# Tokenizer and first recurrence of an eight-core transformer tower: constants in one load, depthwise and pointwise products by halves, work moved between engines

## Chip, cores and metric

One Trainium2 chip, eight NeuronCores. Each core runs the same program on 2 of the 16 images. The time is the device time in microseconds (us) of the slowest core, from launch to end.

## What is computed

The reference is a vision tower: a wavelet tokenizer and four layers (a recurrence with a GELU block, an attention with routed experts, an attention with soft experts, a causal attention with routed and shared experts), all in fp32. The change touches the tokenizer and the recurrence:

```
loc = dwconv(gelu(conv16x16(x)))                    # "pl": patch product
g   = gelu(dwconv(gelu(w1 @ wavelet(x))))           # "pg": wavelet product
h   = (1 - gate) * loc + gate * (w2 @ g + b2)       # gate = 0.5 * (tanh(alpha) + 1)
h   = relu(dwconv_f1(h)); h = relu(dwconv_f2(h)); h = dwconv_f3(loc + h)
t   = layernorm(h) over 192 channels, 49 tokens + class tokens
# dwconv = 3x3 depthwise convolution, then a 192x192 product with bias

# recurrence over time, per channel (w = decay, u = first):
no = max(o, u + k); y = (exp(o-no)*p + exp(u+k-no)*v) / (exp(o-no)*q + exp(u+k-no))
no2 = max(w + o, k); p, q, o = exp(w+o-no2)*p + exp(k-no2)*v, ..., no2
out = (sigmoid(r) * y) @ Wo
```

## The kernel before

**Layout.** The 192 channels lie in two halves of 96 partitions; a free row holds 98 values (7 x 7 positions x 2 images). The images img_a and img_b have a zero border, so a tap of a convolution is a shifted window.

**Loads (L1676 to L1702).** SyncE's queue (SP) issues them in this order: patches, haar, vec (the per-channel constants and taps, 96 rows of 464 bytes), ident (128 rows of 512), the two halves of pg_w1, the two of pl_w, the two of pw (all pointwise weights), and behind a wait for cleared tiles rows (bias rows, broadcast to 128 partitions), clsrow twice, live, mark, inb, wrouter, cmask, then w_kvro (recurrence weights), the GELU block's weights and those of the next layers. vec_loaded counts vec and ident, consts_loaded all eight from rows to cmask.

**Wavelet and patch product (L232 to L261).** VectorE adds and subtracts pairs of patches (L417), TensorE multiplies both with haar (L239), ScalarE (L337) and VectorE (L426) copy the results to bands, and TensorE forms pg's product in two parts (L248) and pl's in two parts (L258), each as its weights arrive. ScalarE applies GELU and writes the images (L329).

**A depthwise convolution** is split by channel half. Half 0 is VectorE's (conv, L393): nine instructions, even taps summed in one tile and odd ones in another (L403 for the first two, L405 for the other seven), then their sum (L408 or L411, signal dw_done). Half 1 is TensorE's (depthwise, L263): nine matmuls with diagonal matrices, evicted by ScalarE (L334 or L375, signal dw_ev). The diagonals are made of ident and the taps: for pg by VectorE (L423, nine instructions), for pl, f1 and f3 by GpSimd (L387, 27), for f2 by ScalarE (L342, nine).

**Pointwise products (pointwise, L275).** For each output half two matmuls, over input half 0 and then 1, behind a wait for both halves (convolved, L283), which also issues filler matmuls on an idle tile (stay_warm, L186; counts in WARM). The order on TensorE is pg's and pl's products, depthwise and pointwise pg, depthwise and pointwise pl, w2, then f1, f2, f3. VectorE makes the mixed image (L444), the clipped one (L461), and between them the small offsets and ln_shift (L451 to L455). ScalarE makes ln_scale from rows (L366) ahead of f1's relus (L370). After f3 VectorE adds its bias row (L468) and the statistics and normalization follow, while TensorE runs 19 fillers (L548) before the transposes (L552).

**Recurrence.** GpSimd forms w_mix from w_kvro (L621, L622: twelve instructions of 96x192). TensorE computes k, v, r (L644). ScalarE copies k (L655) and takes the exponentials (L658, L661). VectorE does the scans (L670, L690, L691) and all between, GpSimd the numerator (L630, L633). VectorE divides with one reciprocal (L701), multiplies each half (L704) and signals once; TensorE projects (L585, two products).

## Time and profile before

| | us |
|---|---|
| three runs, median (lowest to highest) | 239.06 (237.93 to 239.15) |
| the profiled execution, its own time | 240.32 |
| its span on the slowest core (core 7), shortest core | 238.4, 235.2 (core 0) |
| TensorE, VectorE, ScalarE, GpSimd busy in it | 220.6, 118.8, 97.7, 56.1 |

The profile is of one execution. All times in its views are counted from the first instruction of the core; PE is TensorE, DVE VectorE, ACT ScalarE, POOL GpSimd, SPq the queue of SyncE. A line number names the kernel's line that issued an instruction.

### The profile page before, as it was taken

The numbers are of one execution on the slowest core, as the hardware profiler recorded it, in microseconds if no ns is written. First come the engines' busy times: TensorE is split into PE (matmuls) and PEld (weight loads), VectorE is DVE, ScalarE is ACT, GpSimd is POOL, SyncE is SP. The second block draws the span as 40 slices with busy tenths as digits, with TensorE's granted clock in tenths as the row PEclk, the third lists the DMA queues.
The fourth block names the chain that finished last, engine by engine and source line by source line (L and its number), as shares of the span: only waits on it lengthen the run. The fifth ranks groups of instructions, "written<-read, shape, count | busy, mean of one in ns | idle before, by whom it ended". The sixth has DMA issues, their size and how long they took to land.

```text
span 238.4 us, 4702 instructions; the slowest of 8 cores (235.2 to 238.4 us)
## 1 busy us (share of the span) xinstructions
PE 220.6 (93%) x1895; PEld 170.5 (72%) x1895; DVE 118.8 (50%) x339; ACT 97.7 (41%) x192; POOL 56.1 (24%) x76
## 2 busy tenths in 40 slices
PE   7689899889999999999999989889999989899794
PEld 3478568366868699999675748785867668579693
DVE  1683874933396441221527349786062352554633
ACT  2613234446247550011344357776163405562113
POOL 5796790620000220029473400000000001000000
PEclk9999999999979999999999999999999999999998
DMA  5999999996300095299799167000000000000000
GB/s 100 246 244 217 343 307 337 337 328 233 102 0 3 19 355 158 65 264 292 217 235 288 37 160 290 0 0 3 0 0 1 4 0 3 0 0 3 0 3 13
DMA packets 9622, 31.03 MB, mean 130 GB/s; under 512 B 1744, under 2 KB 3100, under 8 KB 9248
## 3 DMA queue, kind: packets, MB, share of 16 engines
q1 hardware_dynamic: 9456, 30.14, 43.4%
q10 hardware_dynamic: 144, 0.59, 0.8%
q8 instruction: 15, 0.25, 0.4%
q14 instruction: 7, 0.06, 0.1%
HBM read 30.64 MB, written 0.08 MB: 129 GB/s over the span
## 4 chain that ended last, share of the span: by engine, by line
PE 72%; DVE 15%; DMA 4%; ACT 3%; issue 2%; SPq 1%; DVEq 0%; ACTq 0%
PE ps L1162 10%; PE ps L1209 7%; PE ps L186 7%; PE ps L1196 5%; PE ps L1428 5%; DMA early<-in_pl_w 4%; PE ps L1448 4%; PE ps L824 3%; PE ps L585 3%; PE ps L1417 2%; DVE early L405 2%; PE ps L1418 2%; PE ps L816 2%; PE ps L864 2%; PE ps L1385 2%
## 5 line engine op out<-in xcount | busy, mean ns | idle before, releaser
L186 PE MATMUL ps<-idle 128*128 128x512 bf16 x169 | 44.2, 391 | 1.3 <-POOL idle L1741 1.3
L186 PEld LDWEIGHTS ps<-idle 128*128 128x128 bf16 x169 | 16.7, 101 | 16.6 <-issue 2.5
L181 ACT ACT_TABLE_LOAD x21 | 26.9, 1283 | 1.1 <-PEq L1969 0.7
L1162 PE MATMUL ps<-xm,big_w 128*128 128x102 f32 (+1 forms) x192 | 23.4, 271 | 0.0
L1229 ACT ACTIVATE early<-ps 128x408 f32<-128x408 f32 (+2 forms) x18 | 7.6, 422 | 38.1 <-PE ps L1196 30.4
L1162 PEld LDWEIGHTS ps<-xm,big_w 128*128 128x128 f32 (+1 forms) x192 | 21.6, 182 | 1.1 <-ACT xm L520 0.3
L1288 DVE TENSOR_TENSOR ht<-early,ps 128x408 f32<-128x408 f32 (+2 forms) x18 | 8.5, 471 | 27.2 <-ACT early L1229 19.5
L1209 PE MATMUL ps<-big_w,ht 128*128 128x192 f32 (+1 forms) x96 | 18.4, 331 | 1.3 <-DVE ht L1288 1.3
L1209 PEld LDWEIGHTS ps<-big_w,ht 128*128 128x128 f32 (+1 forms) x96 | 15.3, 190 | 1.6 <-DVE ht L1288 1.6
L1767 POOL MEMSET early<- 128x384 f32 x1 | 0.4, 418 | 63.5 <-DVE xn L510 63.5
L387 POOL TENSOR_SCALAR early<-ident,vec 96x96 f32<-96x96 f32 x27 | 14.2, 543 | 3.7 <-DMA ident<-in_ident 3.7
L1512 POOL TENSOR_TENSOR soft_w_low<-big_w,soft_w_high 97x1536 fp32r<-97x1536 f32 x4 | 13.8, 3440 | 3.9 <-DVE early L1096 3.6
L515 ACT ACTIVATE std<-mv,eps 128x1 f32<-128x1 f32 x9 | 2.7, 295 | 23.4 <-DVE mv L484 23.4
L1417 PE MATMUL ps<-xw,dispatch_high 128*128 128x384 f32 x32 | 11.4, 356 | 0.8 <-issue 0.8
L1508 POOL CAST soft_w_high<-big_w 97x1536 fp32r<-97x1536 f32 x4 | 5.8, 1462 | 25.8 <-DMA big_w<-in_soft_w 21.1
L1196 PE MATMUL ps<-xm,big_w 64*128 64x102 f32 (+1 forms) x192 | 11.9, 270 | 0.0
L1196 PEld LDWEIGHTS ps<-xm,big_w 64*128 64x128 f32 (+1 forms) x192 | 10.5, 178 | 1.7 <-issue 1.6
L1418 PE MATMUL ps<-xw,dispatch_low 128*128 128x384 f32 x32 | 10.8, 337 | 0.0
L1621 DVE TENSOR_TENSOR xw<-ps,xw 64x768 fp32r<-64x768 f32 x8 | 7.6, 955 | 4.7 <-ACT xw L1546 4.6
L405 DVE SCALAR_TENSOR_TENSOR early<-early,vec 96x98 f32<-96x98 f32 x35 | 9.4, 334 | 0.0
...
L1448 PEld LDWEIGHTS ps<-big_w,ht 128*128 128x128 f32 x48 | 7.7, 190 | 2.3 <-DVE ht L1632 2.3
...
## 6 DMA issues: line engine op xcount, KB each, us to landing
big_w<-in_m_up SPq DMA_DIRECT2D x8, 768.0 KB, 18.9
...
```

The source lines that it names most:

```text
L181: act.activation(warm[:, c:c + 1], eps[:, :], fn)
L186: pe.matmul(ps[:, bank, :], idle[:, 0:128], idle, start=True, stop=True)
L387: ins = pool.tensor_scalar(diagonal[CONVS.index(name)][:, tap, :], ident[0:DH, 0:DH], w, None, ALU.mult)
L405: ins = v.scalar_tensor_tensor(to, x, w, to, ALU.mult, ALU.add)
L1162: m = pe.matmul(ps[0:rows_, 2 * (e % 2) + w, NT * m4:NT * m4 + NT], up[:, w, rows_ * m4:rows_ * m4 + rows_], tok(xm[:, 0, :])[:, :, 0:T], ...
L1196: m = pe.matmul(ps[0:rows_, 2 * (e % 2) + w, NT * m4:NT * m4 + NT], up[at, 2, rows_ * m4:rows_ * m4 + rows_], tok(xm[at, 1, :])[:, :, 0:T] ...
L1209: m = pe.matmul(ps[:, 4 + e % 2, 0:D], x[:, m4, :], down[:, m4, :], start=m4 == 0, stop=m4 == nc_ - 1)
L1417: pe.matmul(o, dt_hi[b][:, c0:c0 + 128], xw[q % 2][b][:, cols], start=True, stop=False)
L1418: m = pe.matmul(o, dt_lo[b][:, c0:c0 + 128], xw[q % 2][b][:, cols], start=False, stop=True)
L1428: m = pe.matmul(ps[64 * b:64 * b + 64, 6 + part, 0:384], ct[:, 2 * q + sc, TP * b:TP * b + TP], hid[2 * sc + b][:, 384 * part:384 * part + ...
L1448: m = pe.matmul(ps[:, 4, 0:D], ub[:, m6, :], soft_w[q][1][:, m6, :], start=m6 == 0, stop=m6 == 5)
L1512: pool.tensor_tensor(w1_lo[e], soft_w[e][0], w1_hi[e], ALU.subtract).then_inc(SS["w_split"], 1)
```

## The change

Constants ident, vec, live, inb, wrouter and cmask become one tile and one load of 128 rows of 1348 bytes, issued behind pg_w1's two halves; haar becomes the last 128 columns of patches. w_kvro goes ahead of rows, clsrow and mark. A nine-tap set of diagonals is one broadcast tensor_tensor, GpSimd makes those of f2 too. Tap 1 of each convolution goes to ScalarE. Pointwise products start with input half 1 as soon as that is evicted and wait for half 0 then. Depthwise pg stands between pl's two partial products. f3's bias becomes a matmul. w_mix is made by six instructions instead of twelve. In the recurrence ScalarE makes kf = k + first and er + 1, GpSimd makes eb, and the division goes by halves.

```diff
-    "start": 8, "haar": 6, "tokenizer": (3, 3, 3, 2, 3, 1),
+    "start": 8, "haar": 6, "tokenizer": (1, 1, 1, 1, 1, 1),
...
+        def make_diagonals(eng, name):
+            return eng.tensor_tensor(diagonal[CONVS.index(name)], ident[0:DH, 0:DH].unsqueeze(1).to_broadcast([DH, 9, DH]),
+                                     taps_of(name, 1).unsqueeze(2).to_broadcast([DH, 9, DH]), ALU.mult)
+        OUT_HALVES = [(0, 1), (1, 0), (1, 0), (0, 1), (1, 0)]
...
-            def pointwise(i):
+            def pointwise(i, conv=None):
                 _, src, bank = PW[i]
-                for oh in range(2):
-                    for k in range(2):
+                for k in (1, 0):
+                    if conv is not None:
+                        pe.wait_ge(S[("dw_done", "dw_ev")[k]], conv + 1)
+                    for oh in OUT_HALVES[i]:
                         m = pe.matmul(ps[0:DH, bank + oh, 0:NC], pw[:, i, k, oh * DH:oh * DH + DH], src[:, k, :],
-                                      start=k == 0, stop=k == 1)
-                    m.then_inc(S["pw_mm"], 1)
+                                      start=k == 1, stop=k == 0)
+                        if k == 0:
+                            m.then_inc(S["pw_mm"], 1)
...
+            patch_products(0)
...
             pe.wait_ge(S["conv_ev"], 2)
             depthwise("pg")
+            patch_products(1)
             pe.wait_ge(S["pw_loaded0"], 16)
-            convolved(0)
-            pointwise(0)
+            pointwise(0, 0)
+            stay_warm(pe, WARM["tokenizer"][0], 4)
...
+            pe.wait_ge(S["consts_loaded"], 16 * 4)
+            pe.matmul(ps[:, 5, 0:D], ident[:, :], row("f3_pwb"), start=True, stop=False)
+            pe.wait_ge(S["img_mixed"], 3)
             depthwise("f3")
...
         def tokenizer_act(act):
+            act.wait_ge(S["haar_mm"], 1)
+            act.activation(bands[:, 0, ...], ps[:, 2, 0:3 * NC], ACT.Copy).then_inc(S["haar_ev"], 1)
+            act.wait_ge(S["vec_loaded"], 16)
...
+            def begin_odd_taps(i):
+                if i > 0:
+                    act.wait_ge(S["dw_done"], i)
+                name = CONVS[i]
+                act.activation(spread(odd_taps), window(CONV[name][0], 0, 0, 1), ACT.Copy, scale=tap(name, 0, 1))\
+                    .then_inc(S["odd_begun"], 1)
...
         def tokenizer_pool(pool):
-            pool.wait_ge(S["vec_loaded"], 32)
-            for name in ("pl", "f1", "f3"):
+            pool.wait_ge(S["vec_loaded"], 16)
+            for name in ("pl", "f1", "f2", "f3"):
+                if name == "f2":
+                    pool.wait_ge(S["zeroed"], 4)
                 if name == "f3":
                     pool.wait_ge(S["dw_mm"], 1)
-                for tap in range(9):
...
+                make_diagonals(pool, name).then_inc(S["pool_diagonal"], 1)
...
-                for tap in range(9):
+                for t in (0, 2, 3, 4, 5, 6, 7, 8):
...
+                        if t == 3:
+                            v.wait_ge(S["odd_begun"], CONVS.index(name) + 1)
+                        ins = v.scalar_tensor_tensor(to, x, tap(name, 0, t), to, ALU.mult, ALU.add)
+                    link(ins, behind=0 if t in (0, 8) else 1)
...
-            link(v.tensor_tensor(h[:, :], ps[:, 5, 0:D], row("f3_pwb"), ALU.add))
-            statistics_dve(v, h[:, :])
+            statistics_dve(v, ps[:, 5, 0:D])
...
+                now = vec[:, :, VEC[m]:VEC[m] + 1].to_broadcast([DH, 2, D])
+                past = small[0:DH, 8:14].rearrange("p (h m) -> p h m", h=2)[:, :, i:i + 1].to_broadcast([DH, 2, D])
+                pool.tensor_tensor(w_mix[:, 0, i, :, :], w_kvro[:, i, :, :], now, ALU.mult)
+                pool.tensor_tensor(w_mix[:, 1, i, :, :], w_kvro[:, i, :, :], past, ALU.mult)\
+                    .then_inc(S["weights_mixed"], 1)
...
         def rwkv_numerator(pool):
+            pool.wait_ge(S["wkv_arg"], 1)
+            pool.tensor_tensor(live_line(eb), live_line(kk), omax[:, :, :, 1:SL], ALU.subtract).then_inc(S["eb_arg"], 1)
...
+            for oh in range(2):
+                ins = act.activation(live_line(kf)[:, oh], k_ps[:, oh], ACT.Identity, bias=col("first", oh))
+            ins.then_inc(S["k_ev"], 1)
...
+            link(v.tensor_tensor(live_line(no), live_line(kf), o0, ALU.max))
             v.tensor_tensor(live_line(e1), o0, live_line(no), ALU.subtract).then_inc(S["wkv_arg"], 1)
+            v.tensor_tensor(live_line(e2), live_line(kf), live_line(no), ALU.subtract).then_inc(S["wkv_arg"], 1)
...
+            link(v.tensor_tensor(den, den, live_line(er), ALU.mult))
             for oh in range(2):
-                ins = v.scalar_tensor_tensor(den[:, oh], live_line(er)[:, oh], 1.0, den[:, oh], ALU.add, ALU.mult)
-            link(ins)
-            link(v.reciprocal(den, den))
-            v.wait_ge(S["num_ready"], 2)
-            for oh in range(2):
-                ins = v.tensor_tensor(tok(z[:, oh, :])[:, :, 0:T], num[:, oh], den[:, oh], ALU.mult)
-            ins.then_inc(S["z_ready"], 1)
+                link(v.reciprocal(den[:, oh], den[:, oh]))
+                v.wait_ge(S["num_ready"], 2)
+                v.tensor_tensor(tok(z[:, oh, :])[:, :, 0:T], num[:, oh], den[:, oh], ALU.mult).then_inc(S["z_ready"], 1)
...
-            sp.dma_start(patches, a["patches"]).then_inc(S["patches_loaded"], 16)
-            sp.dma_start(haar, a["haar"]).then_inc(S["haar_loaded"], 16)
-            sp.dma_start(vec[:, :, :], a["vec"]).then_inc(S["vec_loaded"], 16)
-            sp.dma_start(consts[0][0], consts[0][1]).then_inc(S["vec_loaded"], 16)
+            sp.dma_start(patches_and_haar, a["patches"]).then_inc(S["patches_loaded"], 16)
             for m2 in range(2):
                 sp.dma_start(pg_w1[:, m2, :, :], a["pg_w1"][:, m2, :, :]).then_inc(S[f"pg_loaded{m2}"], 16)
+            sp.dma_start(consts[:, :], a["consts"]).then_inc(S["vec_loaded"], 16)
...
+            sp.dma_start(w_kvro, a["w_kvro"]).then_inc(S["kvro_loaded"], 16)
             sp.wait_ge(S["zeroed"], 4)
-            for dst, src, signal in consts[1:]:
-                sp.dma_start(dst, src).then_inc(S[signal], 16)
-            sp.dma_start(w_kvro, a["w_kvro"]).then_inc(S["kvro_loaded"], 16)
+            sp.dma_start(rows[:, :], a["rows"].partition_broadcast(128)).then_inc(S["consts_loaded"], 16)
+            for at in (0, 64):
+                sp.dma_start(clsrow[at:at + 2, :], a["cls"]).then_inc(S["consts_loaded"], 16)
+            sp.dma_start(xt_store[DH:DH + 1, :, 1:1 + NX], a["mark"]).then_inc(S["consts_loaded"], 16)
```

## Rows read from the trace of the kernel before

**Rows 1.** Spans of the cores, with mean granted TensorE clock.
```profile
core 2: 235.6 us, clock 0.992
...
core 7: 238.4 us, clock 0.989
```

**Rows 2.** The chain of waits of core 7: start us, us, what.
```profile
4.01 9.95 DMA early<-in_pl_w
...
18.13 1.53 PE ps L271 x18
...
32.44 0.92 PE ps L316 x4
33.36 4.10 PE ps L186 x19
```

**Rows 3.** Stretches of core 7; last three columns: granted clock, DMA share, GB/s.
```profile
3.60:6.00 2.40, 2.28 (x8) 0.93 (x6) 0.84 (x2) 0.00 (x0) 0.00 (x0) 1.00 0.68 88
6.00:10.40 4.40, 2.79 (x20) 1.63 (x18) 3.06 (x16) 3.14 (x12) 3.10 (x6) 1.00 0.98 248
...
8.00:11.40 3.40, 2.31 (x24) 2.15 (x24) 2.64 (x13) 3.06 (x12) 3.40 (x7) 1.00 1.03 265
...
14.00:25.20 11.20, 10.85 (x106) 9.15 (x107) 6.41 (x28) 3.65 (x12) 7.51 (x15) 1.00 1.03 231
...
66.00:69.50 3.50, 3.50 (x13) 2.62 (x12) 3.43 (x10) 0.82 (x3) 0.00 (x0) 0.51 0.00 0
```

**Rows 4.** Order of time on SyncE's queue: start us, us of the issue, line, tile.
```profile
0.74 0.41 SPq L1685 DMA_DIRECT2D early<-in_patches  x1
...
2.13 0.43 SPq L1688 DMA_DIRECT2D ident<-in_ident  x1
```

**Rows 5.** DMA issues: size, us from issue to landing.
```profile
early<-in_patches SPq DMA_DIRECT2D x1, 294.0 KB, 3.6
...
ident<-in_ident SPq DMA_DIRECT2D x1, 64.0 KB, 5.1
```

**Rows 6.** Order of time on TensorE, pg's product: start us, us, what, idle before.
```profile
8.56 1.26 PE L248 MATMUL ps<-early 128*96 128x98 f32 x12 [1.08 <-DMA early<-in_pg_w]
10.35 1.26 PE L248 MATMUL ps<-early 128*96 128x98 f32 x12 [0.53 <-DMA early<-in_pg_w]
```

**Rows 7.** Order of time on VectorE, tokenizer.
```profile
7.31 1.71 DVE L423 TENSOR_SCALAR early<-ident,vec 96x96 f32<-96x96 f32 x9
...
14.09 0.26 DVE L408 TENSOR_TENSOR early<-early 96x98 f32<-96x98 f32 x1
...
21.60 0.54 DVE L444 SCALAR_TENSOR_TENSOR early<-ps,small,early 96x98 f32<-96x98 f32 x2 [3.65 <-ACT early L359]
...
22.63 1.70 DVE L405 SCALAR_TENSOR_TENSOR early<-early,vec 96x98 f32<-96x98 f32 x7
...
25.30 0.41 DVE L455 SCALAR_TENSOR_TENSOR ln_shift<-rows,live,clsrow 128x192 f32<-128x192 f32 x1
...
26.25 1.87 DVE L405 SCALAR_TENSOR_TENSOR early<-early,vec 96x98 f32<-96x98 f32 x7
```

**Rows 8.** Order of time on VectorE, recurrence.
```profile
44.63 0.36 DVE L694 TENSOR_TENSOR split_w<-split_w 96x204 f32<-96x204 f32 x1
45.03 0.68 DVE L695 TENSOR_TENSOR split_w<-split_w 96x204 f32<-96x204 f32 x1
...
46.21 1.42 DVE L701 RECIPROCAL split_w<-split_w 96x204 f32<-96x204 f32 x1
```

**Rows 9.** GpSimd: a costly group (busy us, mean ns), then its order of time.
```profile
L387 POOL TENSOR_SCALAR early<-ident,vec 96x96 f32<-96x96 f32 x27 | 14.2, 543 | 3.7 <-DMA ident<-in_ident 3.7
...
25.29 1.04 POOL L621 TENSOR_SCALAR split_w<-attn_w,vec 96x192 f32<-96x192 f32 x1 [3.78 <-DMA attn_w<-in_w_kvro]
...
44.87 0.62 POOL L633 TENSOR_TENSOR split_w<-split_w 96x204 f32<-96x204 f32 x1
...
107.41 3.44 POOL L1512 TENSOR_TENSOR soft_w_low<-big_w,soft_w_high 97x1536 fp32r<-97x1536 f32 x1
```

More of the change, by code:

```diff
@@ L52 @@
 NROW = _at
+CONSTS = {}
+_at = 0
+for _n, _w in [("ident", 128), ("vec", 2 * NVEC), ("live", 2), ("inb", 6), ("wrouter", 34), ("cmask", T)]:
+    CONSTS[_n] = (_at, _w)
+    _at += _w
+NCONST = _at
 EARLY = 11136
@@ L120, in vit_tower @@
         ht = sb("ht", 128, 8, NX)
-        ident = sb("ident", 128, 128)
+        consts = sb("consts", 128, NCONST)
         rows = sb("rows", 128, NROW)
-        vec = sb("vec", DH, 2, NVEC)
         clsrow = sb("clsrow", 128, D)
-        live = sb("live", 128, 2)
         ln_scale = sb("ln_scale", 128, D)
         ln_shift = sb("ln_shift", 128, D)
-        inb = sb("inb", 128, 6)
         soft_high = sb("soft_high", 128, SOFT_HIGH)
         soft_high_at = nc.sbuf_base - 4 * SOFT_HIGH
-        wrouter = sb("wrouter", 128, 2, 17)
-        cmask = sb("cmask", 128, T)
         stats = sb("stats", 128, 6)
@@ L141, in vit_tower @@
         idle = sb("idle", 128, 256)[:, :].bitcast(BF16)
+        ident, live, inb, cmask = (cut(consts, CONSTS[n][0], CONSTS[n][1]) for n in ("ident", "live", "inb", "cmask"))
+        vec = cut(consts, CONSTS["vec"][0], 2, NVEC, rows=DH)
+        wrouter = cut(consts, CONSTS["wrouter"][0], 2, 17)
         xt = xt_store[0:DH, :, 1:1 + NX]
@@ L191, in vit_tower @@
         pg_w1 = cut(early, 1152, 2, 3, D)
-        haar = cut(early, 2304, 128)
-        pw = cut(early, 2816, 6, 2, D, rows=DH)
+        pw = cut(early, 3020, 6, 2, D, rows=DH)
         RB = SIDE * NB
         NC = NP * NB
-        patches = cut(early, 5120, 6, NC)
+        patches_and_haar = cut(early, 2304, 6 * NC + 128)
+        patches, haar = cut(early, 2304, 6, NC), cut(early, 2304 + 6 * NC, 128)
         bands = cut(early, 5708, 2, 3, NC)
@@ L241, in tokenizer_pe, with patch_products @@
             stay_warm(pe, WARM["haar"], 4)
+            def patch_products(part):
+                pe.wait_ge(S[f"pl_loaded{part}"], 16)
+                for oh in range(2):
+                    for k in range(3 * part, 3 * part + 3):
+                        m = pe.matmul(ps[0:DH, oh, 0:NC], pl_w[:, k, oh * DH:oh * DH + DH], patches[:, k, :],
+                                      start=k == 0, stop=k == 5)
+                    if part == 1:
+                        m.then_inc(S["conv_mm"], 1)
             for m2 in range(2):
@@ L251, in tokenizer_pe @@
                         m.then_inc(S["conv_mm"], 1)
-            pe.wait_ge(S["patches_loaded"], 16)
-            for part in range(2):
-                pe.wait_ge(S[f"pl_loaded{part}"], 16)
-                for oh in range(2):
-                    for k in range(3 * part, 3 * part + 3):
-                        m = pe.matmul(ps[0:DH, oh, 0:NC], pl_w[:, k, oh * DH:oh * DH + DH], patches[:, k, :],
-                                      start=k == 0, stop=k == 5)
-                    if part == 1:
-                        m.then_inc(S["conv_mm"], 1)
+            patch_products(0)
             def depthwise(name):
@@ L308, in tokenizer_pe @@
             depthwise("f2")
-            convolved(3)
-            pointwise(4)
+            stay_warm(pe, WARM["tokenizer"][3], 4)
+            pointwise(4, 3)
             stay_warm(pe, WARM["tokenizer"][5], 4)
-            pe.wait_ge(S["img_mixed"], 4)
+            pe.wait_ge(S["consts_loaded"], 16 * 4)
+            pe.matmul(ps[:, 5, 0:D], ident[:, :], row("f3_pwb"), start=True, stop=False)
+            pe.wait_ge(S["img_mixed"], 3)
             depthwise("f3")
-            convolved(4)
-            for k in range(2):
-                m = pe.matmul(ps[:, 5, 0:D], dw3[:, k, :], pw[:, 5, k, :], start=k == 0, stop=k == 1)
+            stay_warm(pe, WARM["tokenizer"][4], 4)
+            for k in (1, 0):
+                pe.wait_ge(S[("dw_done", "dw_ev")[k]], 5)
+                m = pe.matmul(ps[:, 5, 0:D], dw3[:, k, :], pw[:, 5, k, :], start=False, stop=k == 0)
             m.then_inc(S["f3_mm"], 1)
@@ L441, in tokenizer_dve @@
             v.wait_ge(S["dw_mm"], 2)
-            for half in range(2):
-                v.wait_ge(S["pw_mm"], 5 + half)
+            for n, half in enumerate(OUT_HALVES[2]):
+                v.wait_ge(S["pw_mm"], 5 + n)
                 v.scalar_tensor_tensor(window(img_a, half), spread(ps[0:DH, 4 + half, 0:NC]), gate[:, half:half + 1],
@@ L458, in tokenizer_dve @@
             v.wait_ge(S["dw_mm"], 3)
-            for half in range(2):
-                v.wait_ge(S["pw_mm"], 9 + half)
+            for n, half in enumerate(OUT_HALVES[4]):
+                v.wait_ge(S["pw_mm"], 9 + n)
                 v.scalar_tensor_tensor(window(img_a, half), spread(ps[0:DH, 2 + half, 0:NC]), offset[:, half:half + 1],
@@ L596, in vit_tower @@
         kk, wst, omax, ea, eb, e1, e2, bv, pst, qst, er, no = seq
+        kf = cut(early, 9044, 2, NB, SL, rows=DH)
         z = ht[0:DH, 0:2, :]
```

146 lines of the change are left out of this document (61 added, 85 removed).

## Prediction

> **What bounds the kernel now.** I read the spans first, then the chain of waits of core 7, then the order of time on each engine. The slowest core sets the time, and the cores differ early: core 7 ends 2.8 us after core 2 [rows 1]. Its chain [rows 2] starts with DMA: the second half of pl_w lands at 13.96, and TensorE's product with it starts at 14.00. From there the tokenizer (to 33.4) alternates between VectorE's nine-tap convolutions, TensorE's pointwise products and an eviction; then come 4.10 us of filler matmuls, and the recurrence, which VectorE carries to 48.1. After 49 us nothing is edited, so it should shift as a block. In the loads the reader is to see that 3.6 to 6.0 us ran at 88 GB/s and the next stretch at 248 [rows 3]: the slow stretch carries haar, vec and ident, in 464 and 512 byte rows.
>
> **Loads.** patches landed at 0.74 + 3.6 = 4.3 and ident at 2.13 + 5.1 = 7.2 [rows 4, 5]: 2.9 us for three small loads. haar now rides in the rows of patches: 64 KB at 248 GB/s, 0.3 us. The constants (168 KB, 1348 byte rows) come behind both pg halves. No row shows such a load; bounds are 0.7 us (bytes at 248 GB/s) and 1.8 (a whole pg half, the distance of its two starts [rows 6]); I take 1.3. So the pg halves land at 5.9 and 7.7, constants at 9.0 (1.8 later than ident), pl halves at 10.9 and 12.7 (1.3 earlier).
>
> **TensorE up to depthwise pl.** pg's products are 0.9 us a half, so they end by 9.3 behind the six haar fillers; GELU of pg follows the constants, about 9.7; VectorE's single 96x864 multiply for pg's diagonals takes 0.17 + 864 x 0.95 ns = 1.0 (by 0.26 for 98 elements and 0.36 for 204 [rows 7, 8]) against 1.71 for nine [rows 7], done at 10.0. Then half of the patch product 10.9 to 11.8, depthwise pg (1.53 [rows 2]) to 13.3, now ahead of the last load and not behind it, the other half to 14.2, pointwise pg 0.7, one filler: depthwise pl starts at 15.1, was 18.13 [rows 2]. **-3.0.** Convolution pg on VectorE runs 10.0 to 12.3, cover of 1.9 us until 14.2.
>
> **To the mixed image.** From depthwise pl to L444 at 21.6 it was 3.5 us [rows 2, 7]. Two fillers fewer on the way (0.43) and products that start on TensorE's half, against a wait for the second convolution, whose odd tap ScalarE must first begin behind two GELUs: **-0.3**.
>
> **f1, f2, f3.** Each convolution loses one of nine VectorE instructions (0.23, as 1.70 is for seven [rows 7]), but tap 2 now waits for tap 0: -0.2 each, -0.6. The products by halves leave one of four matmuls ahead of the first eviction: -0.2 behind f2. Behind f1 they gain nothing, since VectorE's ln_shift ends at 25.7, just when ScalarE's first relu does. f3's last product has two of four left behind the convolution: 0.92 [rows 2] becomes 0.5, -0.4, and depthwise on one half image gives 0.1. **-1.3.** f3_pwb is a matmul in TensorE's idle time now. L468 (0.36) leaves VectorE, but the 19 fillers at 33.36 last 4.10 [rows 2] and the transposes come behind them: nothing.
>
> **Recurrence.** Off VectorE: the difference eb (0.28), one of two instructions for no (0.2) and e2 (0.25): -0.7. ScalarE needs 0.65 for k plus first, while VectorE scans and does ea (1.2): covered. GpSimd's eb (0.62, as L633 [rows 9]) ends at about 1.9 us after kvr_mm, ScalarE's exponential of it in time. The +1 moves to ScalarE: -0.15. The reciprocal (1.42 for 204 elements [rows 8]) by halves, 0.77 each with the fixed part twice, with one multiply between: +0.15, and the first half of the projection is done early: -0.4. **-1.1.**
>
> **What it newly collides with.** GpSimd's 27 multiplies of 0.54 [rows 9] become four tensor_tensor of 96x864, its 12 of 0.76 to 1.04 become six of 96x384, and kvro, now ahead of rows, lands earlier: 864 KB of pw and its own 576 behind 12.7, at the 231 GB/s of 14.0 to 25.2 [rows 3], give 18.9 instead of 25.3. So the mixing runs from about 19 to 25.5, under convolutions f1 and f2; before, f1 had GpSimd silent, and f2 and f3 had it beside them. Two rows price it. f2 had GpSimd's tensor_scalar beside it and its seven taps took 1.87 for 1.70: 0.09 per GpSimd instruction [rows 7, 9]. But in the recurrence L694 takes 0.36 and L695, same shape, both inputs in SBUF, 0.68, and ends 0.23 behind GpSimd's tensor_tensor L633 [rows 8, 9]: 0.32 of waiting. The new ones are tensor_tensor, so I go by the second row: four of six meet a convolution on the path, 4 x 0.32 = 1.3, and 0.1 for eb. **+1.4**; bounds 0.5 (0.09 each) and, with whole instructions waited out, the slower rival's price. The Trainium skill (SBUF — State Buffer, Who interferes with whom) says that a Vector instruction with two SBUF inputs and a reading GpSimd instruction shut each other out, the later one until the first is done; L695 agrees, the seven taps don't in size; by it alone the sum would be that rival's.
>
> SP's queue: kvro moves ahead of rows, clsrow and mark; live, inb, wrouter and cmask ride in the constants, four issues fewer. ScalarE's ln_scale waits for rows and stands ahead of the f1 relus. It would be wanted at about 20.9. Bytes up to it (864 + 576 + 872 KB from 12.7) give 22.7 at 231 GB/s and 21.4 at the 265 of 8.0 to 11.4 [rows 3]; the small loads that slowed the 231 are partly gone, so I take 21.4, 0.5 late. The bounds are 1.8 and 0, as the collision may make convolution f1 late by as much: **+0.5**. Behind it wait the f1 relus, and for them TensorE's f2 and VectorE's conv f2.
>
> **Sum.** -3.0 - 0.3 - 1.3 - 1.1 + 1.4 + 0.5 = -3.8. The profiled execution was 240.32 (span 238.4 and 1.9 around it), so 236.5; the three runs shown have median 239.06, 1.3 below it. I forecast 239.06 - 3.8 = **235.3**.
>
> **Rivals.** (1) No collision: GpSimd reads in gaps as beside the taps of f2, and rows are in time. -5.7 + 0.5 (0.09 for each of six) is -5.2: 233.9. For: 0.09 in the very instruction concerned. Against: L695, on the very instruction form that comes.
> (2) Slower: GpSimd's long multiplies hold VectorE's second input for their length. L1512 takes 3.44 for 1536 elements [rows 9], so 1.9 for 864 and 0.9 for 384. Then in convolution pg only one or two taps pass between two of them, it meets those of f1, f2 and f3, and ends at 18.4 instead of 12.3; needed at 14.2, that is +4.2. Convolution pl then lies under the mixing, some three of 0.9 beyond the gaps, +2.2; TensorE, idle for 4 us, falls to 0.51 of its clock as it did at 66 us [rows 3], +1. With -5.7 and the 0.5: +2.2, 241.3. It decides from the point where the wait in convolution pg is over its 1.9 us of cover. For: L695. Against: the taps of f2 would have waited 0.3 and more for each, not 0.09.
> (3) The merge does nothing: loads go by bytes alone, 61 KB more ahead of pl_w, landing at 14.2. The new order (depthwise pg ahead of it) still starts depthwise pl at 16.0. -3.8 + 0.9 = -2.9: 236.2. For: the DMA share was 0.68 at 88 GB/s [rows 3], so the queues were not idle. Against: bytes alone do not explain 88 beside 248.
> (4) The clock: the tokenizer's fillers between its products fall from 17 to 8 and TensorE waits 9.3 to 10.9 for pl_w. A fall like that of 66.0 to 69.5, at 0.51 [rows 3], costs up to 1.7: 237.0. Against: from 8.0 to 11.4 it was busy 2.31 of 3.40 us and kept 1.00.
>
> **Chances.** Forecast 0.40, (1) 0.25, (2) 0.13, (3) 0.12, (4) 0.08, 0.02 other. No change means within 1.2 us, 0.5%, about what a measurement of this kernel tells. (2) gives slower, and its milder forms, with one or two of its waits, no change: slower 0.10, same 0.08, faster 0.82. The range goes from 232.2 (no collision at all and the constants at 0.7, 232.8, less half the spread of the runs shown) to 239.8 (the forecast with rows at 22.7 and half of (2)'s waits, 3.2); beyond it lies most of (2) and the tails, some 2 in 10.
>
> **What would show it.** Right: depthwise pl starting 3 us earlier on core 7, 2 to 2.5 on core 2; convolution pg over before the second half of the patch product; ln_scale waiting under 1 us. Each convolution tap that takes over 0.5 us, and ends just behind a GpSimd tensor_tensor, speaks for (2); taps at 0.31 for (1). Clock 0.5 before 33 us speaks for (4). Fillers ending before the transposes' input would show that L468 did count. The forecast is wrong if the stage from 49 us on changes its length by over 1 us, or if the front gain is under 1 us.

## The result and the profile after

Slower: 249.06 us (median of 4 runs, 246.14 to 249.69) against 239.11 (4 runs), a ratio of 1.040 with a 95% interval of 1.031 to 1.049. The forecast of 235.3 was wrong in sign, and 241.3, the time of rival (2), was still too low. Executions in which the cores of one die ran at a lower granted clock are left out of every ratio here, though not out of the medians. The profiled execution took 249.13. Its cores, to be set beside [rows 1]:

```profile
core 1: 241.8 us, clock 0.976
core 2: 247.0 us, clock 0.941
core 3: 242.1 us, clock 0.982
...
core 7: 245.0 us, clock 0.965
```

The slowest core is now core 2, and the slow cores are those with the lowest clock: before, no core was under 0.989. GpSimd's order of time on core 2 (start, length, both in us) and VectorE's in the same stretch, which answers to [rows 7] (L245 makes diagonals, L654 and L655 are the mixing, L440 is the line of the seven later taps, L443 their sum):

```profile
8.54 4.11 POOL L245 TENSOR_TENSOR early<-consts 96x864 f32<-96x864 f32 x2 [4.97 <-DMA consts<-in_consts]
12.61 1.64 POOL L245 TENSOR_TENSOR ht<-consts 96x864 f32<-96x864 f32 x1
14.22 1.64 POOL L245 TENSOR_TENSOR early<-consts 96x864 f32<-96x864 f32 x1
18.45 0.82 POOL L654 TENSOR_TENSOR split_w<-attn_w,consts 96x384 f32<-96x384 f32 x1 [2.59 <-DVE small L466]
19.23 0.84 POOL L655 TENSOR_TENSOR split_w<-attn_w,small 96x384 f32<-96x384 f32 x1
...
22.45 0.84 POOL L655 TENSOR_TENSOR split_w<-attn_w,small 96x384 f32<-96x384 f32 x1
```

```profile
8.49 1.05 DVE L245 TENSOR_TENSOR early<-consts 96x864 f32<-96x864 f32 x1 [1.11 <-DMA consts<-in_consts]
10.21 0.31 DVE L436 TENSOR_SCALAR early<-early,consts 96x98 f32<-96x98 f32 x1 [0.66 <-ACT early L355]
10.56 6.11 DVE L440 SCALAR_TENSOR_TENSOR early<-early,consts 96x98 f32<-96x98 f32 x7
...
18.56 5.07 DVE L440 SCALAR_TENSOR_TENSOR early<-early,consts 96x98 f32<-96x98 f32 x7
...
26.99 1.70 DVE L440 SCALAR_TENSOR_TENSOR early<-early,consts 96x98 f32<-96x98 f32 x7
```

Seven taps take 1.70 us when GpSimd is silent (26.99). Under the diagonals they take 6.11, under the mixing 5.07. The view of the one line L440, for the two stretches (ns: shortest, median, longest):

```profile
L440 DVE SCALAR_TENSOR_TENSOR early<-early,consts x7: 305/602/1683, 10.6 to 16.4; 96x98 f32<-96x98 f32 x7
...
L440 DVE SCALAR_TENSOR_TENSOR early<-early,consts x7: 305/878/880, 18.6 to 23.3; 96x98 f32<-96x98 f32 x7
```

The three long taps of convolution pg start 0.08 behind the start of a GpSimd tensor_tensor and last 1.68, its 1.64 and the rest of their own work; a tap costs a whole instruction, not 0.32. Between two of GpSimd's instructions exactly one tap gets through. GpSimd pays as well: the first of its two in 4.11 took 2.50, behind VectorE's own 1.05. TensorE and its clock on core 2:

```profile
13.65 0.58 PE L302 MATMUL ps<-early 96*96 96x98 f32 x4
17.02 0.97 PE L302 MATMUL ps<-early 96*96 96x98 f32 x4 [2.79 <-DVE early L443]
...
18.20 3.15 PE L291 MATMUL ps<-early 96*96 96x98 f32 x18
...
23.98 2.27 PE L302 MATMUL ps<-early 96*96 96x98 f32 x12 [1.33 <-DVE early L443]
```

```profile
core 2: us, PE busy (x) PEld busy (x) DVE busy (x) ACT busy (x) POOL busy (x), PEclk, DMA share, GB/s
...
10.00:16.70 6.70, 4.23 (x49) 4.05 (x47) 6.43 (x8) 2.25 (x8) 5.86 (x4) 1.00 1.01 236
16.70:24.00 7.30, 5.65 (x29) 4.70 (x29) 6.98 (x17) 1.29 (x4) 4.84 (x6) 0.50 1.00 255
24.00:33.00 9.00, 8.99 (x46) 7.35 (x47) 4.48 (x19) 3.05 (x10) 0.00 (x0) 0.50 1.02 364
33.00:40.50 7.50, 7.50 (x41) 6.81 (x41) 4.48 (x18) 2.11 (x4) 0.00 (x0) 0.50 1.01 309
40.50:48.00 7.50, 7.38 (x47) 4.58 (x46) 3.11 (x11) 2.28 (x5) 0.00 (x0) 1.00 0.99 336
```

TensorE waits 2.79 us for convolution pg and its clock is at 0.50, 1.2 GHz, from 16.7 to 40.5: depthwise pl takes 3.15 for 18 products where it took 1.53 to 1.78. The table has the stages as means over the eight cores, from the starts of their first instructions in the traces (depthwise pl is L271 before and L291 after, the mixed image L444 and L476, the clipped L461 and L493, f3's product L316 and L339, kvr L644 and L678); the projection alone goes by the start of its last product, since the change starts the first one early. The last column has the two profiled executions of the kernel of e9 and e16 below, and is used further down.

| us | before | after | e9, e16 |
|---|---|---|---|
| to depthwise pl (slowest core) | 16.2 (18.0) | 18.0 (19.0) | 15.2 (16.3) |
| to the mixed image | 3.6 | 8.1 | 3.75 |
| to the clipped image | 7.7 | 9.6 | 7.8 |
| to f3's product | 3.3 | 3.25 | 2.7 |
| to kvr | 5.7 | 5.7 | 6.0 |
| to the projection | 10.8 | 10.3 | 10.2 |
| to the end | 189.0 | 189.5 | 189.5 |

### The profile page after: what moved, and what is told of

It reads as the page before. It is cut to its first block, busy times and chain, and to the rows that moved or that the text cites. A ratio compares the mean times of both kernels' runs of the same rounds, so it can differ in the third digit from the quotient of the medians.

```text
span 247.0 us, 4640 instructions; the slowest of 8 cores (241.8 to 247.0 us)
## 1 busy us (share of the span) xinstructions
PE 229.6 (93%) x1888; PEld 179.5 (73%) x1888; DVE 123.7 (50%) x322; ACT 97.7 (40%) x191; POOL 44.4 (18%) x48
## 4 chain that ended last, share of the span: by engine, by line
PE 76%; DVE 16%; ACT 4%; issue 3%; POOL 0%; DVEq 0%; ACTq 0%; POOLq 0%
PE ps L193 9%; PE ps L1192 9%; PE ps L1239 7%; PE ps L1226 5%; PE ps L1458 5%; DVE early L440 4%; PE ps L291 4%; PE ps L1478 4%; PE ps L854 3%; PE ps L616 2%; PE ps L1447 2%; PE ps L302 2%; PE ps L1448 2%; PE ps L846 1%; PE ps L1415 1%
## 5 line engine op out<-in xcount | busy, mean ns | idle before, releaser
L193 PEld LDWEIGHTS ps<-idle 128*128 128x128 bf16 x160 | 16.3, 104 | 16.2 <-issue 2.4
L1239 PE MATMUL ps<-big_w,ht 128*128 128x192 f32 (+1 forms) x96 | 18.4, 331 | 1.3 <-DVE ht L1318 1.3
L440 DVE SCALAR_TENSOR_TENSOR early<-early,consts 96x98 f32<-96x98 f32 x35 | 16.4, 533 | 0.4 <-DVE early L440 0.3
L302 PE MATMUL ps<-early 96*96 96x98 f32 x40 | 8.0, 373 | 4.1 <-DVE early L443 4.1
L302 PEld LDWEIGHTS ps<-early 96*96 96x96 f32 x40 | 6.6, 265 | 6.3 <-DVE early L443 4.5
L291 PEld LDWEIGHTS ps<-early 96*96 96x96 f32 x72 | 10.7, 247 | 0.6 <-DVE early L476 0.4
L291 PE MATMUL ps<-early 96*96 96x98 f32 x72 | 10.9, 334 | 0.0
L1448 PE MATMUL ps<-xw,dispatch_low 128*128 128x384 f32 x32 | 10.8, 337 | 0.0
```

The lines of the kernel that those rows point to most:

```text
L193: pe.matmul(ps[:, bank, :], idle[:, 0:128], idle, start=True, stop=True)
L291: m = pe.matmul(ps[0:DH, 6 + i % 2, 0:NC], diagonal[i][:, tap, :], window(CONV[name][0], 1, dy, dx), start=tap == 0, stop=tap == 8)
L302: m = pe.matmul(ps[0:DH, bank + oh, 0:NC], pw[:, i, k, oh * DH:oh * DH + DH], src[:, k, :], start=k == 1, stop=k == 0)
L440: ins = v.scalar_tensor_tensor(to, x, tap(name, 0, t), to, ALU.mult, ALU.add)
L1239: m = pe.matmul(ps[:, 4 + e % 2, 0:D], x[:, m4, :], down[:, m4, :], start=m4 == 0, stop=m4 == nc_ - 1)
L1448: m = pe.matmul(o, dt_lo[b][:, c0:c0 + 128], xw[q % 2][b][:, cols], start=False, stop=True)
```

## The experiments

Ratios are to the kernel before, run together with each set, with 95% intervals; its medians there were 239.99 (e1 to e4), 239.08 (e5 to e8), 239.42 (e9 to e12), 239.11 (e13 to e15) and 239.60 (e16, e17). An "old" form is that of before. "us" is a median. The ratio of e6 rests on two executions, 244.16 and 244.89.

| run | edit | us | ratio |
|---|---|---|---|
| e1 | after; both multiplies of GpSimd old | 241.41 | 1.006 (1.003-1.009) |
| e2 | after; old filler counts | 245.90 | 1.024 (1.021-1.027) |
| e3 | both | 240.04 | 1.000 (0.998-1.002) |
| e4 | before; new recurrence | 239.41 | 0.997 (0.995-1.000) |
| e5 | e2; mixing old | 242.07 | 1.011 (1.007-1.015) |
| e6 | e2; diagonals old | 244.37 | 1.022 (1.017-1.028) |
| e7 | e3; f2's diagonals on VectorE | 237.18 | 0.994 (0.991-0.997) |
| e8 | e7; constants ahead of pg | 237.47 | 0.993 (0.990-0.996) |
| e9 | e3; f1's diagonals on VectorE | 237.53 | 0.991 (0.989-0.993) |
| e10 | e9; new filler counts | 238.38 | 0.995 (0.992-0.998) |
| e11 | e9; eb on VectorE | 237.89 | 0.993 (0.990-0.996) |
| e12 | before; both multiplies new | 246.53 | 1.030 (1.027-1.032) |
| e13 | e9; patch product unsplit | 238.40 | 0.998 (0.995-1.000) |
| e14 | e9; loads apart | 238.72 | 0.998 (0.996-1.000) |
| e15 | e9; constants ahead of pg | 238.05 | 0.997 (0.994-1.000) |
| e16 | e9 again | 237.49 | 0.994 (0.991-0.996) |
| e17 | e9; loads apart, product unsplit | 239.15 | 0.999 (0.997-1.002) |

**GpSimd's forms, fillers, recurrence.** The edit of e1 (e2 is the filler line alone, e3 has both, e4 is the kernel before with the four functions of the recurrence from after):

```
-                make_diagonals(pool, name).then_inc(S["pool_diagonal"], 1)
+                for t in range(9):
+                    ins = pool.tensor_scalar(diagonal[CONVS.index(name)][:, t, :], ident[0:DH, 0:DH], tap(name, 1, t), None, ALU.mult)
+                ins.then_inc(S["pool_diagonal"], 1)
...
-                pool.tensor_tensor(w_mix[:, 0, i, :, :], w_kvro[:, i, :, :], now, ALU.mult)
+                for half in range(2):
+                    pool.tensor_scalar(w_mix[:, 0, i, half, :], w_kvro[:, i, half, :], col(m, half), None, ALU.mult)
...
-    "tokenizer": (1, 1, 1, 1, 1, 1)
+    "tokenizer": (3, 3, 3, 2, 3, 1)
```

> The changed kernel with GpSimd's ten long tensor_tensor (four sets of diagonals, six of the mixing) put back into tensor_scalar instructions (36 of 96x96, twelve of 96x192); nothing else. Collision theory: VectorE's taps fall from up to 1.68 us to 0.31 to 0.42, convolution pg ends within 3 us of its start, TensorE is never idle for over 1.5 us, and the time is 233 to 236. Filler theory (the clock fell because 17 fillers became 8): the clock still falls to 0.5 in the tokenizer on most cores, and the time stays over 241.

> The changed kernel with the old filler counts (3, 3, 3, 2, 3, 1) in the tokenizer; GpSimd's long instructions stay. Collision theory: the taps of convolutions pg and pl still take 1.68 and 0.88, L476's mixed image still comes at 24 to 26 us, the clock may fall for a shorter time; 242 to 246. Filler theory: the clock stays at 1.00 up to 33 us and the time is 236 to 239.

> Both edits together: tensor_scalar on GpSimd and the old fillers. Collision theory: within 1 us of the kernel with tensor_scalar alone, 233 to 236, as the fillers then change little. Filler theory: much faster than tensor_scalar alone, by 5 us or more. If neither edit explains the loss, both stay over 243.

> The kernel before with the recurrence of the changed kernel alone (k plus first and er plus 1 on ScalarE, the difference eb on GpSimd, the division by halves, the projection's products each behind its half). The prediction gave this part -1.1 us. The trace of the changed kernel reads -0.5: eb's tensor_tensor on GpSimd holds up VectorE's two instructions of ea (1.01 us for 0.55). So 238.0 to 239.0, ratio 0.996 to 1.000; if the part is harmless and as forecast, 238.0; a ratio over 1.002 would mean that it loses.

With GpSimd's multiplies in tensor_scalar form nearly the whole loss is gone with the new filler counts (e1, 1.006) and all of it with the old ones (e3), so it was the form. The time of e1 was met by neither theory of loss as I had put it: it is over the 233 to 236 of the collision, and seven cores are at half clock somewhere between 23 and 37 us, as the filler theory had it; but the filler counts alone leave 1.024 of 1.040 (e2). The fillers matter beside the form: the old counts take 1.6% off the change (e2) and 0.6% off e1; of e2's cores none is at half clock for more than 7 us at a stretch before 50, where cores 0, 2 and 5 of the change are for 24. But e3 gives nothing over before, where the other terms promised 5 us. Its GpSimd and TensorE on core 2 say where the next wait is:

```profile
9.50 10.49 POOL L424 TENSOR_SCALAR early<-consts 96x96 f32<-96x96 f32 x18 [5.92 <-DMA consts<-in_consts]
19.96 5.19 POOL L424 TENSOR_SCALAR ht<-consts 96x96 f32<-96x96 f32 x9
25.14 4.73 POOL L424 TENSOR_SCALAR early<-consts 96x96 f32<-96x96 f32 x9
```

```profile
20.09 1.75 PE L291 MATMUL ps<-early 96*96 96x98 f32 x18 [0.77 <-DVE early L478]
...
25.25 1.75 PE L291 MATMUL ps<-early,ht 96*96 96x98 f32 x18 [1.87 <-issue]
...
29.97 1.75 PE L291 MATMUL ps<-early 96*96 96x98 f32 x18 [1.16 <-issue]
```

The change gives GpSimd a fourth convolution, f2, which ScalarE built before. Nine tensor_scalar take 5 us, and depthwise f1, f2 and f3 start 0.10 us behind the end of their diagonals (19.99, 25.15 and 29.87 by start and length).

**One form at a time, and f2's diagonals elsewhere.** e5 and e6 undo the mixing and the diagonals alone; e7 and e8:

```
-        MADE_BY = {"pg": ("dve", 1), "pl": ("pool", 1), "f1": ("pool", 2), "f2": ("pool", 3), "f3": ("pool", 4)}
+        MADE_BY = {"pg": ("dve", 1), "pl": ("pool", 1), "f1": ("pool", 2), "f2": ("dve", 2), "f3": ("pool", 3)}
...
             conv("pl")
+            v.wait_ge(S["zeroed"], 4)
+            make_diagonals(v, "f2").then_inc(S["dve_diagonal"], 1)
...
+            sp.dma_start(consts[:, :], a["consts"]).then_inc(S["vec_loaded"], 16)
             for m2 in range(2):
                 sp.dma_start(pg_w1[:, m2, :, :], a["pg_w1"][:, m2, :, :]).then_inc(S[f"pg_loaded{m2}"], 16)
-            sp.dma_start(consts[:, :], a["consts"]).then_inc(S["vec_loaded"], 16)
```

(what stands below the last "..." is e8's)

> The changed kernel with the old filler counts and GpSimd's mixing back as twelve tensor_scalar; the four diagonal builds stay tensor_tensor of 96x864. Theory: a VectorE instruction with two inputs in SBUF waits for the whole of a GpSimd tensor_tensor, not of a tensor_scalar. Then convolution pg still ends near 17 us (13 to 14 with tensor_scalar diagonals), convolution pl's taps fall to 0.25 to 0.31 each, and all diagonals are ready by 16 us, so depthwise f2 and f3 wait for none: 3 us lost at pg against the kernel with both forms undone, 1.9 us won back at f2 and f3, so 1.00 to 1.01 of the time before (240 to 242). Rival, the mixing is as bad as the diagonals whatever its form (bandwidth of GpSimd's port): taps of convolution pl stay at 0.5 or more and the ratio stays at 1.02.

> The changed kernel with the old filler counts and the diagonals back as 36 tensor_scalar; the six mixing multiplies stay tensor_tensor of 96x384. Theory: the front runs as in the kernel with both undone (depthwise pl at 15 to 16 us), f2's and f3's diagonals are late as there (GpSimd needs 36 x 0.57 = 20.6 us from the constants at 8.5 to 9.5, so depthwise f3 starts at 29 to 30), and the mixing falls at 29 to 34, with two or three waits of up to 0.84 in convolution f3 at most: ratio 1.000 to 1.010. Rival, the mixing alone makes most of the loss: ratio 1.015 or more.

> The changed kernel with the old filler counts, GpSimd in tensor_scalar form for the diagonals of pl, f1, f3 and for the mixing, and f2's diagonals as one 96x864 tensor_tensor (1.05 us) on VectorE in its 2.1 us of idle time behind convolution pl. Theory: what is missing from the predicted gain in the kernel with both forms undone (ratio 0.9998) is GpSimd's queue, since f2's nine tensor_scalar there end at 24.0 to 25.2 and f3's at 28.7 to 29.8, and TensorE's depthwise start 0.1 us behind each. So f2's depthwise starts at 22.9 to 23.7, f3's at 27 to 28, mixing ends by 33, kvr at 34.5 to 36 (36.1 to 38.5 there): 1.9 to 2.3 us less, ratio 0.990 to 0.993. Rival, the front never had more than this to give (odd taps handed to ScalarE and products by halves cost as much as they bring): ratio 0.997 to 1.003.

> As the kernel with f2's diagonals on VectorE, but the merged constants are issued ahead of both pg halves, as ident and vec were before. Prediction's theory: the constants then land at 6 to 6.5 us in place of 8.5 to 9, both pg halves 1.3 us later (7.5 and 9), pl_w as before; GELU pg at 9.9 in place of 9.4 to 9.7, GpSimd's first diagonals 2 us earlier. As depthwise pg waits for pl_w's first half anyway, the time moves by less than 0.5 us: ratio between the two 0.998 to 1.003. Rival, the constants' late landing holds the whole chain (convolution pg, diagonals, GELU): 1 us or more faster than its twin.

e5 came out just above what was expected (1.011 for at most 1.010), with convolution pg ending at 17.6 on core 2 and convolution pl's seven taps back at 1.91. e6 was far worse than expected, 1.022 for at most 1.010. The mixing fell under convolution f3 on every core, and its slowest core, core 2, shows it most. GpSimd there, and the taps of convolution f3 (L442, the line of the seven taps in e3 to e9):

```profile
28.73 0.83 POOL L656 TENSOR_TENSOR split_w<-attn_w,consts 96x384 f32<-96x384 f32 x1
29.51 0.82 POOL L657 TENSOR_TENSOR split_w<-attn_w,small 96x384 f32<-96x384 f32 x1
...
32.66 0.82 POOL L657 TENSOR_TENSOR split_w<-attn_w,small 96x384 f32<-96x384 f32 x1
```

```profile
L442 DVE SCALAR_TENSOR_TENSOR early<-early,consts x7: 305/306/4474, 29.1 to 34.7; 96x98 f32<-96x98 f32 x7
```

One tap waited 4.47 us, through the rest of one multiply and five more of 0.82 in a row, until GpSimd had none left, and the seven took 5.86. On the seven other cores three to five taps took 0.88 to 1.06 each, as in the change, and the seven 3.5 to 4.7. e7 brought 0.6% of the 0.7 to 1.0% expected: depthwise f2 starts at 23.2 to 24.2 and f3 at 26.7 to 27.8, and of GpSimd's diagonals only f1's are still late (depthwise f1 at 19.3 to 20.6); no core is at half clock ahead of 63 us. e8 is the same within the interval: the constants' late place behind pg costs nothing that the time shows.

**f1's diagonals on VectorE, and the terms alone.** e9 is e7 with f1 in f2's place; e10 takes the filler line of the change; e11 and e12:

```
-            pool.tensor_tensor(live_line(eb), live_line(kk), omax[:, :, :, 1:SL], ALU.subtract).then_inc(S["eb_arg"], 1)
+            v.tensor_tensor(live_line(eb), live_line(kk), o1, ALU.subtract).then_inc(S["eb_arg"], 1)
```

```
-                for tap in range(9):
-                    w = vec[:, 1, TAPS[name] + tap:TAPS[name] + tap + 1]
-                    ins = pool.tensor_scalar(diagonal[CONVS.index(name)][:, tap, :], ident[0:DH, 0:DH], w, None, ALU.mult)
+                make_diagonals(pool, name).then_inc(S["pool_diagonal"], 1)
...
-                    pool.tensor_scalar(w_mix[:, 0, i, half, :], w_kvro[:, i, half, :], col(m, half), None, ALU.mult)
+                pool.tensor_tensor(w_mix[:, 0, i, :, :], w_kvro[:, i, :, :], now, ALU.mult)
```

> As the kernel with f2's diagonals on VectorE, but it is f1's that VectorE builds behind convolution pl (one 96x864 tensor_tensor), and GpSimd's tensor_scalar build pl, f2, f3. There GpSimd ended f1's diagonals at 19.2 to 20.5 and depthwise f1 started at 19.3 to 20.6, 0.3 to 1.5 us behind the mixed image. Theory: GpSimd's queue is what is left of the loss; here f1 starts at 18.9 to 19.5 on every core, f2's diagonals are ready by 20.5 (wanted at 22.7) and f3's by 26 (wanted at 26.2). Depthwise f3 starts at 26.2 to 27.0, ratio to before 0.989 to 0.992, 0.5 us under its twin. Rival: VectorE's convolution f1 sets the pace there anyway, so no difference beyond 0.2 us.

> As the kernel with f1's diagonals on VectorE, but with the change's filler counts (one each in place of 3, 3, 3, 2, 3, 1). Theory: fillers are in the way where VectorE's convolution is over before them (behind depthwise pg, pl and f1, 0.2 to 0.43 us each), but without them TensorE is idle for more of this stage and its clock falls to 0.5 on some cores: with the waits on GpSimd gone, fewer than in the earlier pair (1.0058 against 0.9998 with the old counts). Ratio 0.988 to 0.996, half-clock stretches between 20 and 32 us on one to four cores. Rival: the counts cost nothing once no wait is over 1 us, then 0.985 to 0.988 and no half-clock stretch ahead of 60 us.

> As the kernel with f1's diagonals on VectorE, with the difference eb back on VectorE (0.35 for 204 elements, some 0.28 of pace). In the changed kernel VectorE's pair for ea takes 0.92 to 1.01 where it was 0.55, since GpSimd's eb shuts it out. Theory: the gift to GpSimd is taken back by that wait, so from kvr to the projection there is no difference, at most 0.1 us either way: ratio within 0.001 of its twin. Rival (the prediction's sum): VectorE loses 0.28 more, so 0.25 us slower than its twin.

> The kernel before with nothing changed but the form of GpSimd's multiplies: three 96x864 tensor_tensor in place of 27 tensor_scalar, six 96x384 tensor_tensor in place of twelve. Theory: a VectorE instruction with two SBUF inputs waits for the end of a GpSimd tensor_tensor. The diagonals then run from 6.7 to 12, and convolution pg loses 1 to 1.5 us, covered on TensorE by pl_w's product; the mixing runs from 21.3 to 26.2, and convolution f2 (23.5 to 26.1 before) has three or four taps of 0.83, so it ends 1 to 1.5 us later, and all behind it: ratio 1.004 to 1.007. By the forecast's 0.32 for each GpSimd instruction it would be 0.4 to 0.6 us, ratio 1.002. Rival: the loss needs the change's other edits, then 0.997 to 1.001.

e9 frees depthwise f1 (18.8 to 19.7) but can't be told from e7 in time. e10 is a little slower. Its profiled execution, at 240.10 one of its longest, is so by one core:

```profile
core 3: 233.3 us, clock 0.996
...
core 7: 238.5 us, clock 0.971
```

Core 7 is at half clock from 24 to 31 us and starts f3's product at 32.1, the others at 28.4 to 29.5. Those others end at 233.3 to 234.7, where the cores of e9 end at 234.5 to 236.3: the fillers buy safety, not speed. e12 isolates the cause: the kernel before with nothing but GpSimd's form changed loses 3.0%, 7.1 us, some five times what I expected of it. GpSimd and VectorE on core 2:

```profile
6.24 3.22 POOL L238 TENSOR_TENSOR early<-ident,vec 96x864 f32<-96x864 f32 x2 [2.66 <-DMA ident<-in_ident]
17.59 2.01 POOL L238 TENSOR_TENSOR early<-ident,vec 96x864 f32<-96x864 f32 x1 [8.12 <-PE ps L282]
...
24.61 0.84 POOL L630 TENSOR_TENSOR split_w<-attn_w,vec 96x384 f32<-96x384 f32 x1
```

```profile
6.28 4.51 DVE L431 TENSOR_SCALAR early<-ident,vec 96x96 f32<-96x96 f32 x9
10.71 0.45 DVE L434 COPY early<-ps 128x294 f32<-128x294 f32 x1
...
18.13 1.57 DVE L416 TENSOR_TENSOR early<-early 96x98 f32<-96x98 f32 x1
...
23.33 3.73 DVE L413 SCALAR_TENSOR_TENSOR early<-early,vec 96x98 f32<-96x98 f32 x7
```

```profile
L431 DVE TENSOR_SCALAR early<-ident,vec x9: 255/257/1667, 6.3 to 10.5; 96x96 f32<-96x96 f32 x9
```

What I had missed stands at the head of VectorE's rows: of its own nine tensor_scalar of 96x96, with one input in SBUF, the first two took 1.66 and 1.67 for 0.26, on every core, each as long as one of GpSimd's two long multiplies. Behind them stands the copy of the bands, at 10.71 where it was at 8.30 on this core; for that copy pg's second product waits, and so everything. The mixing then costs convolution f1 1.8 us (3.73 for its taps, 1.92 before), and every core is at half clock for 3 to 10 us in all between 11 and 39, seven of them after 26.

The length of GpSimd's instruction is not what does it. Its tensor_scalar of 96x192 takes up to 1.03 us beside VectorE's taps (0.76 alone), longer than a tensor_tensor of 96x384 with its 0.84, and the taps beside it still take 0.31 to 0.40 (e9, convolution f2 on core 2). No run has GpSimd's diagonals as short tensor_tensor of 96x96; L695 [rows 8, 9] shows the wait beside one of 0.62.

**Where the gain of the front went.** The edits of e13 and e14; e17 has both:

```
             patch_products(0)
+            patch_products(1)
...
             depthwise("pg")
-            patch_products(1)
```

```
-            sp.dma_start(patches_and_haar, a["patches"]).then_inc(S["patches_loaded"], 16)
+            sp.dma_start(patches_and_haar[:, 0:6 * NC], a["patches"][:, 0:6 * NC]).then_inc(S["patches_loaded"], 16)
+            sp.dma_start(haar, a["patches"][:, 6 * NC:6 * NC + 128]).then_inc(S["haar_loaded"], 16)
+            sp.dma_start(consts[0:DH, 128:LIVE], a["consts"][0:DH, 128:LIVE]).then_inc(S["vec_loaded"], 16)
+            sp.dma_start(consts[:, 0:128], a["consts"][:, 0:128]).then_inc(S["vec_loaded"], 16)
...
-            sp.dma_start(consts[:, :], a["consts"]).then_inc(S["vec_loaded"], 16)
```

> The kernel with f1's diagonals on VectorE, with both halves of the patch product ahead of depthwise pg again, as before the change. The prediction gave the split 1 us and more (depthwise pg done ahead of pl_w's second half) on the core whose pl_w landed at 13.96. Theory: on the other cores pl_w lands at 11.3 to 12.0, so depthwise pg starts at 12.0 to 12.8 in place of 10.6 to 11.7, but pointwise pg and depthwise pl follow at the same place: depthwise pl at 14.6 to 15.6 as in its twin, ratio to before within 0.002 of it (0.991). Rival, the split is where the front's gain lies: depthwise pl 0.6 us or more later, ratio 0.994 or more.

> The kernel with f1's diagonals on VectorE, with the loads apart and in the order of before: patches, haar, vec, ident, pg, pl, pw (the rest of the constants with the late loads). The prediction gave the merging most of its -3.0. Theory: pl_w's second half lands at 11.3 to 12.5 on most cores either way (11.2 to 14.0 in two profiles of the old loads, median 11.8), ident at 5 to 6.6 in place of 8.5 for the merged load, and only the worst core of eight differs: depthwise pl at 14.7 to 16.5, median 0.3 us later than in its twin, slowest core 1 us later; ratio to before 0.991 to 0.995. Rival, the prediction's: 1.3 to 3 us later on every core, ratio 0.998 or more.

> The kernel with f1's diagonals on VectorE, and the merged constants issued ahead of both pg halves. Theory: nothing waits for GpSimd or for the constants any more, so 0 to 0.3 us under its twin, ratio to before 0.989 to 0.992; the rest of the gain that the prediction wanted isn't there. Rival, the late constants still cost 0.5 us or more: ratio under 0.989.

> The kernel with f1's diagonals on VectorE, unchanged, on one chip with the kernel whose whole front is as before. The earlier calls gave it and its kin 0.991 to 0.997. Expected 0.991 to 0.996.

> The kernel with f1's diagonals on VectorE, with loads apart as before and the patch product unsplit as before: the whole of what the prediction's -3.0 stands for is undone, all else of the change stays. Theory from the milestones: the split is worth 0.8 us on every core (depthwise pl at 15.4 to 16.4 unsplit, 14.4 to 15.6 split), the merging nothing on five cores and 1 to 1.7 us on the late ones (14.5 to 17.3 apart, never over 15.7 merged). So depthwise pl at 15.4 to 18, the time 1.0 to 2.0 us over its twin: ratio 1.000 to 1.003. Rival: the front is worth the predicted 3.0 us on the slowest core in the median run too, ratio 1.004 or more. Rival 2: worth under 0.5 us, ratio within 0.002 of its twin.

Depthwise pl starts at 14.6 to 16.3 in e9 and e16 (mean 15.2), 15.4 to 16.4 unsplit (15.9), 14.5 to 17.3 with the loads apart (15.6) and 15.2 to 17.8 with both (16.4). So the split is worth 0.7 us in the mean, which I had not expected of e13, and the merging mostly takes the late cores away. In time e13 and e14 can't be told from e15 beside them (0.998, 0.998 and 0.997), though e15 is e9 but for the place of the constants, which moved nothing in e8; I had expected 0.989 to 0.992 of it and up to 0.995 of e14. e16 and e17 ran side by side, twelve times each: 237.49 and 239.15, 1.7 us for the whole front.

## Why the prediction was wrong, point by point

**What it newly collides with (+1.4): the step that failed.** The mechanism was named, but the price was taken as 0.32 per GpSimd instruction, from L695, where the wait was what was left of a short L633. What a wait costs is the remaining length of GpSimd's tensor_tensor, here up to 1.64, and one tap passes between two. The slower rival had this, with 1.9 and 0.9 for 1.64 and 0.84, convolution pg to end at 18.4 (16.97) and +2.2 for convolution pl (its seven taps 5.07 for 2.00 on this core before, +3.1). I gave it 0.13 because f2's taps had cost only 0.09 each beside GpSimd's tensor_scalar; that row was of the other form. e1, e5, e6 and e12 show that the form decides. The Trainium skill (SBUF — State Buffer, Who interferes with whom) says that a VectorE instruction with two SBUF inputs contends with a GpSimd instruction that reads SBUF, and that the later one is blocked until the first is done; for GpSimd's tensor_tensor the trace agrees, 1.68 for 0.31. It says so too of VectorE's tensor_scalar in a two-port mode, and L431 with its 1.67 agrees. For GpSimd's tensor_scalar the measurement decides against it: taps beside 0.57 us of it take 0.31 to 0.40.

That the slower rival fell short too, by 7.8 us, has three terms (estimates): the gain of 5.7 that it still counted, of which e9 shows 1.9 (239.42 to 237.53); the clock, 4.7 for 1; and convolution pl, 3.1 for 2.2. Against them stands convolution pg, over at 17.0 and not at 18.4.

**The clock (+1 in that rival, a chance of 0.08 for rival 4).** It fell to 0.50 for 24 us on cores 0, 2 and 5, which end at 246.4 to 247.0; cores 1, 3 and 6, with the same waits and 7 to 10 us at half clock ahead of 50, end at 241.8 to 242.2. So, as an estimate, some 4.7 us of the slowest cores' loss is clock. I had taken its price from [rows 3], where it lasts 3.5 us. That row was no case of an idle TensorE either, as the rival had it: on core 7 before it was busy for 10.73 of the 11 us ahead of 66.

**Loads and split (-3.0).** The size was off by its base. Mean over cores it is -1.0, and the latest core's start went from 18.0 to 16.3; in time 1.7. The step took core 7, whose pl_w landed at 13.96, for the kernel. There it came true, 17.97 before and 14.66 and 15.24 in e9 and e16; on core 2, where 2 to 2.5 was forecast, depthwise pl started at 15.43 before and at 15.61 and 15.45 then. That lateness moves from core to core and from run to run.

**To the mixed image (-0.3) and f1 to f3 (-1.3).** +0.1, and mixed image to kvr 16.7 before and 16.5 in e9 and e16. The missing tap gives 0.10 a convolution, not 0.2, and only where GpSimd is silent: f1 takes 2.34 from its first tap to its sum in the change, on every core, and 2.44 before on core 7, where GpSimd was silent too. In e9 and e16, with GpSimd's multiplies beside all three, VectorE's part of f1, f2 and f3 is no shorter in the mean (2.6, 2.95, 2.8 us for 2.5, 2.6, 2.7 before). In f2 VectorE stands idle for up to 0.25 between two taps, and why is open. f3's product begins 0.7 earlier behind the clipped image, but 19 fillers hold the transposes, as the prediction said of L468.

**The fourth set of diagonals: a step that wasn't there.** The prediction counted "27 multiplies become four" and didn't ask what moving f2 from ScalarE costs GpSimd's queue. In the long form GpSimd had all four by 15.9; in the short form they come too late, which costs some 0.6 to 0.9% (e3 1.000; e7 0.994, e9 0.991, e16 0.994, of other sets of runs).

**Recurrence (-1.1).** -0.6 (e4: kvr to the projection's last product 10.8 to 10.2, ratio 0.997). GpSimd's eb gives nothing back, since it shuts VectorE's pair for ea out; with eb on VectorE (e11) the same stretch is 10.10 for 10.19, and the times can't be told apart. First e9, then e11, both on core 5: start and length of the scan, ea, and in e11 eb:

```profile
37.31 0.59 DVE L711 TENSOR_TENSOR_SCAN split_w<-split_w 96x208 f32<-96x208 f32 x1 [2.12 <-ACT split_w L692]
37.93 0.92 DVE L715 SCALAR_TENSOR_TENSOR split_w<-split_w,consts 96x102 f32<-96x102 f32 x2
```

```profile
37.60 0.59 DVE L709 TENSOR_TENSOR_SCAN split_w<-split_w 96x208 f32<-96x208 f32 x1 [2.12 <-ACT split_w L690]
38.23 0.56 DVE L713 SCALAR_TENSOR_TENSOR split_w<-split_w,consts 96x102 f32<-96x102 f32 x2
38.70 0.36 DVE L716 TENSOR_TENSOR split_w<-split_w 96x204 f32<-96x204 f32 x1
```

**Rows late (+0.5).** Nothing in the change itself: ln_scale ran at 29.9 on core 2, when its rows had long landed. In e9 and e16, where f1 comes on time, the step is there in part: ln_scale waited 0.15 to 1.5 us for mark, the last load of its group, on 9 of 16 cores (before, on none), and on three it held the f1 relus. Depthwise f2 started 4.1 to 4.5 behind depthwise f1 there, 3.9 to 4.1 on the others. **The rest of the kernel** kept its length within 0.5 us, as forecast.

Still open: why one tap waited through five multiplies on one core of e6 and through one on the others, how much of a loss of clock each wait brings, and what of the 1.7 us of the front is merging and what split in time.
